# Softmax weights of a pre-LN attention block: wide transposes replaced by a narrow turn and a 0/1 matmul

**Profiler page.** One profiled execution on the slowest core, in us unless ns is written; L12 is line 12 of the kernel. 1 busy time (PEld: TensorE's weight loads), 2 busy tenths in 40 slices (PEclk: granted clock), 3 DMA queues, 4 the chain that ended last, 5 costly groups with the idle time before them and its releaser, 6 DMA issues.

```text
span 425.4 us, 9067 instructions
## 1 busy us (share of the span) xinstructions
PE 394.9 (93%) x3022; PEld 359.8 (85%) x3022; DVE 347.7 (82%) x878; ACT 306.0 (72%) x600; POOL 306.1 (72%) x314
## 2 busy tenths in 40 slices
PE   1849699999999999999999999999999999999886
PEld 0636498989899898989899898989899998988785
DVE  3697978888888888888889888888889886886965
ACT  1647859778786969788786969788786869575330
POOL 2165365978788896978787896969787896955542
PEclk9988889999999999999999999999999999999999
DMA  6600002050504032040505031140505020202022
GB/s 210 270 7 2 1 8 93 15 186 2 197 2 194 5 114 85 37 160 0 197 0 197 0 128 69 49 148 0 197 0 197 0 100 2 99 2 96 4 101 99
DMA packets 6230, 34.82 MB, mean 82 GB/s; under 512 B 896, under 2 KB 1856, under 8 KB 2368
## 3 DMA queue, kind: packets, MB, share of 16 engines
q1 hardware_dynamic: 5584, 33.95, 21.0%
q10 hardware_dynamic: 624, 0.59, 0.5%
HBM read 17.76 MB, written 16.78 MB: 81 GB/s over the span
## 4 chain that ended last, share of the span: by engine, by line
PE 85%; DVE 6%; DMA 3%; issue 1%; ACT 1%; SPq 1%; POOL 1%; DVEq 0%; ACTq 0%; POOLq 0%
PE acc L910 43%; PE acc L899 19%; PE stage L861 12%; PE spread L861 7%; PE logit L947 4%; DMA x_tok<-in_L_attn_x_dram 3%; DVE ln_stats L587 1%; DVE u_ch L674 1%; DVE w_sq L647 1%; PE logit L861 1%; DVE u_lo L680 1%; DVE x1t_lo L539 1%; ACT u_hi L410 0%; PE logit L963 0%; DVE x L704 0%
## 5 line engine op out<-in xcount | busy, mean ns | idle before, releaser
L315 POOL TENSOR_TENSOR x<-x,z_scaled 128x512 f32<-128x512 f32 x60 | 78.0, 1315 | 16.2 <-ACT z_scaled L420 16.1
L308 POOL TENSOR_TENSOR u_lo<-u_ch,u_hi 128x1024 fp32r<-128x1024 f32 x29 | 69.8, 2406 | 16.4 <-ACT u_hi L410 16.0
L374 POOL TENSOR_TENSOR x_tok<-x_tok,bias 128x2048 f32<-128x2048 f32 x16 | 73.7, 4605 | 0.0
L392 ACT ACTIVATE x1t_hi<-stage 128x1024 fp32r<-128x1024 f32 x31 | 31.9, 1029 | 43.3 <-PE stage L861 43.3
L441 ACT ACTIVATE xn<-x_tok,ln_rstd 128x256 f32<-128x256 f32 x124 | 53.0, 507 | 6.0 <-POOL ln_rstd L333 6.0
L910 PE MATMUL acc<-wo_hi,u_hi 128*128 128x256 f32 x256 | 54.0, 293 | 2.5 <-DVE u_lo L680 1.5
L320 POOL TENSOR_TENSOR ln_m<-ln_stats 128x8 f32<-128x8 f32 (+1 forms) x33 | 7.0, 212 | 68.4 <-DVE ln_stats L713 41.7
L910 PE MATMUL acc<-wf_hi,x1t_hi 128*128 128x256 f32 x256 | 55.4, 298 | 0.1
L647 DVE SCALAR_TENSOR_TENSOR w_sq<-w_sq,spread 128x1024 f32<-128x1024 f32 x32 | 39.0, 1220 | 20.0 <-PE spread L861 20.0
L333 POOL TENSOR_TENSOR ln_rstd<-ln_var,neg_half 128x8 f32<-128x8 f32 (+1 forms) x33 | 53.3, 1615 | 2.6
L910 PE MATMUL acc<-wo_hi,u_lo 128*128 128x256 f32 x256 | 52.2, 286 | 0.0
(11 more groups left out here) (93 smaller groups left out, 958.3 us busy)
## 6 DMA issues: line engine op xcount, KB each, us to landing
x_tok<-in_L_attn_x_dram SPq DMA_DIRECT2D x15, 1024.0 KB, 5.5
out_dram<-x SPq DMA_DIRECT2D x15, 1024.0 KB, 4.2
x_tok<-in_L_attn_x_dram SPq DMA_DIRECT2D x2, 512.0 KB, 6.2
out_dram<-x SPq DMA_DIRECT2D x2, 512.0 KB, 2.6
raw_q<-in_L_attn_W_qkv_dram ACTq DMA_DIRECT2D x1, 256.0 KB, 5.8
raw_o<-in_L_attn_W_out_dram SPq DMA_DIRECT2D x1, 256.0 KB, 7.8
raw_f<-in_L_ffn_weight_dram ACTq DMA_DIRECT2D x1, 256.0 KB, 8.0
bias<-in_L_attn_b_out_dram SPq DMA_DIRECT2D x1, 128.0 KB
```

The source lines that it names most:

```text
L308: nc.gpsimd.tensor_tensor(u_lo[:, c], u_ch[:, c], u_hi[:, c].bitcast(F32), ALU.subtract).then_inc(u_lo_ready, 1)
L315: nc.gpsimd.tensor_tensor(x1[:, q, pair], x1[:, q, pair], z_scaled[:, pair], ALU.add).then_inc(out_ready, 1)
L374: nc.gpsimd.tensor_tensor(x_tok[:, slot], x_tok[:, slot], bias[:].unsqueeze(1).to_broadcast([P, TILES, D]), ALU.add).then_inc(biased, 1)
```

**Old kernel.**

| what | value |
|---|---|
| time, median of 3 runs | 424.53 us (424.49 to 425.15) |
| profiled execution, span | 425.4 us |
| PE busy, share of span | 394.9 us, 93% |
| DVE busy | 347.7 us, 82% |
| ACT, POOL busy | 306.0 us and 306.1 us, 72% each |
| PE busy from 100 to 300 us | 200.0 of 200.0 us, granted clock 1.00 |
| PE share of the chain that ended last | 85% |
| ACT `logit_sb<-logit` 128x256 (L448), mean, from 100 to 350 us | 384 ns |
| ACT read of an accumulator (L402), mean, same stretch | 198 ns |
| DVE `pi_tiles` (L639), mean, same stretch | 380 ns |
| DVE op on 128x128 (L620, L633), mean, same stretch | 292 and 291 ns |

**Computes.**

```python
w = (layernorm(x) @ W_qkv.T).reshape(B, N, h, d).transpose(0, 2, 1, 3)
norm = jnp.sqrt(jnp.sum(w * w, axis=-2, keepdims=True))
w_normed = w / jnp.maximum(norm, 1e-12)
logits = jnp.sum(w_normed * w_normed, axis=-1) * temp[None, :, :]
Pi = jax.nn.softmax(logits, axis=1)                     # over the heads
Pi_n = Pi / (jnp.sum(Pi, axis=-1, keepdims=True) + 1e-08)
dots = jnp.einsum('bhn,bhnd->bhd', Pi_n, w * w)[:, :, None, :]
attn = 1.0 / (1.0 + dots)
out = -(w * Pi[..., None]) * attn
x = x + out.transpose(0, 2, 1, 3).reshape(B, N, D) @ W_out.T + b_out
x = x + ffn(layernorm(x))     # one 256x256 product with a folded low-rank term
```

**Patch.** The scaled softmax weights stay in PSUM (`expd`). ScalarE copies them to a high fp32r part, VectorE subtracts it to get a low part, and both stand side by side as 32 columns for each token tile in `pi_pair`. TensorE turns them with two 128x128 transposes into the first half of the bank `logit`, ScalarE copies the 128x256 result to `pi_rows` (fp32r) and sums its rows. Then `spread` is written by four matmuls with 256 moving columns each for each half of the channels, whose stationary matrices (`widen`) hold 0 and 1 and are built once at the start. The sums over tokens come from two one-column matmuls on `pi_rowsum`, in place of one matmul on `pi_tiles` and two masked sums on VectorE.

```diff
-            def widen_pi(b, c):
-
-                reach(act, spread_done, CH * (b - 1) + c + 1)
-                reach(act, pi_ready, b + 1)
-                heads = pi[:, :, c * HC:(c + 1) * HC]
-                nc.scalar.activation(pi_wide[:, c].rearrange("p t (h e) -> p t h e", e=DH),
-                                     heads.unsqueeze(3).to_broadcast([P, TILES, HC, DH]),
-                                     ACT.Copy).then_inc(pi_wide_ready, 1)
+            def pi_high(b):
+
+                reach(act, pi_rows_done, b)
+                reach(act, pi_ready, b + 1)
+                nc.scalar.activation(pi_pair[:, :, 0], expd, ACT.Copy).then_inc(pi_hi_ready, 1)
+
+            def save_pi_rows(b):
+
+                reach(act, spread_done, CH * b)
+                reach(act, pi_rows_done, b + 1)
+                nc.scalar.activation(pi_rows[:], logit_rows, ACT.Copy,
+                                     accum_out=pi_rowsum[:]).then_inc(pi_rows_ready, 1)
...
                 if there(i):
-                    widen_pi(i, 0)
-                    widen_pi(i, 1)
+                    pi_high(i)
                 if there(i + 2):
                     normalise(i + 2, s % 2, (s + 2) % RING, 0)
+                if there(i):
+                    save_pi_rows(i)
...
+            def widen_weights():
+
+                dve.wait_ge(consts_ready, 1)
+                nc.vector.tensor_reduce(head_sel[:], ident[:].rearrange("p (g h) -> p h g", h=H), AX.X,
+                                        ALU.add).then_inc(f_chain, 1)
+                nc.vector.tensor_reduce(strip_sel[:], ident[:].rearrange("p (j w) -> p j w", w=STRIP), AX.X,
+                                        ALU.add).then_inc(f_chain, 1)
+                dve.wait_ge(f_chain, CH + 3)
+                nc.vector.tensor_copy(widen_all[:].rearrange("p c (h e) -> p c h e", e=DH),
+                                      head_sel[:].rearrange("p (c h) -> p c h", c=CH).unsqueeze(3)
+                                      .to_broadcast([P, CH, HC, DH])).then_inc(widen_ready, 1)
+                dve.wait_ge(f_chain, CH + 4)
+                dve.wait_ge(widen_ready, 1)
+                for j in range(STRIPS):
+                    nc.vector.tensor_scalar(widen[:, j], widen_all[:], strip_sel[:, j:j + 1], None,
+                                            ALU.mult).then_inc(widen_ready, 1)
...
-                nc.vector.tensor_tensor(pi[:], expd, exp_inv[:].unsqueeze(2).to_broadcast([P, TILES, H]),
-                                        ALU.mult).then_inc(soft_chain, 1)
-
-            def softmax_tiles(b):
-
-                reach(dve, soft_chain, 4 * b + 4)
-                nc.vector.tensor_reduce(pi_tiles[:], pi[:].rearrange("p t h -> p h t"), AX.X,
-                                        ALU.add).then_inc(pi_ready, 1)
+                nc.vector.tensor_tensor(expd, expd, exp_inv[:].unsqueeze(2).to_broadcast([P, TILES, H]),
+                                        ALU.mult).then_inc(pi_ready, 1)
+
+            def softmax_low(b):
+
+                reach(dve, pi_hi_ready, b + 1)
+                nc.vector.tensor_tensor(pi_pair[:, :, 1], expd, pi_pair[:, :, 0].bitcast(F32),
+                                        ALU.subtract).then_inc(pi_lo_ready, 1)
...
-                if c == 0:
-
-                    for e in range(CH):
-                        nc.vector.scalar_tensor_tensor(out=own_pi[:, e], in0=pi_sum[:, e * HC:(e + 1) * HC], scalar=1.0,
-                                                       in1=head_mask[:], op0=ALU.mult, op1=ALU.mult,
-                                                       accum_out=pi_tot[:, e:e + 1]).then_inc(attn_chain, 1)
...
                     residual(i - 1, (s - 1) % RING, k)
+                    if k == 0:
+                        softmax_low(i)
...
                 for c in range(CH):
-                    quarters = w_sq[:, q, c].rearrange("p (k j n) -> p j k n", j=STRIPS, n=P)
                     for j in range(STRIPS):
-                        ins = nc.tensor.matmul(logit_rows[j * STRIP:(j + 1) * STRIP], coef[:, c], quarters[:, j],
+                        ins = nc.tensor.matmul(logit_rows[j * STRIP:(j + 1) * STRIP], coef[:, c],
+                                               w_sq[:, q, c, j * QT * P:(j + 1) * QT * P],
                                                start=(c == 0), stop=(c == CH - 1))
...
+            def pi_to_rows(b):
+
+                reach(pe, pi_lo_ready, b + 1)
+                for k in range(QT):
+                    ins = transpose(logit[:, k * P:(k + 1) * P],
+                                    pi_pair[:, k * STRIPS:(k + 1) * STRIPS].bitcast(F32).rearrange("p j l h -> p (j l h)"))
+                ins.then_inc(pi_rows_done, 1)
+
             def spread_pi(b, c):
 
                 reach(pe, u_ready, CH * b + c)
                 if c == 0:
-                    reach(pe, pi_ready, b + 1)
-                    nc.tensor.matmul(pi_sum, ones[:], pi_tiles[:], start=True, stop=True)
-                reach(pe, pi_wide_ready, CH * b + c + 1)
-                for t in range(TILES):
-                    ins = transpose(spread[:, t * P:(t + 1) * P], pi_wide[:, c, t])
+                    reach(pe, pi_rows_ready, b + 1)
+                    for e in range(CH):
+                        nc.tensor.matmul(pi_tot[:, e:e + 1], widen_all[:, e], pi_rowsum[:], start=True, stop=True)
+                for j in range(STRIPS):
+                    ins = nc.tensor.matmul(spread[:, j * QT * P:(j + 1) * QT * P], widen[:, j, c], pi_rows[:],
+                                           start=True, stop=True)
                 ins.then_inc(spread_done, 1)
...
                 for k in range(PAIRS):
+                    if k == PAIRS - 1:
+                        pi_to_rows(i)
                     project_y(i - 1, k)
                 spread_pi(i, 0)
```

More of the change, by code:

```diff
@@ L82, in preln_block @@
         spread_halves = spread[:].rearrange("p (c n) -> p c n", c=CH)
-        pi_sum = logit[:, 0:H]
-        pi_tot = logit[:, H:H + CH]
+        pi_tot = logit[:, QT * P:QT * P + CH]
         ones = sb("ones", [P, P])
@@ L134, in preln_block @@
         exp_inv = sb("exp_inv", [P, TILES])
[L135 to L138, removed]
+        pi_pair = sb("pi_pair", [P, TILES, 2, H], F32R)
+        pi_rows = sb("pi_rows", [P, QT * P], F32R)
+        pi_rowsum = sb("pi_rowsum", [P, 1])
+        head_sel = sb("head_sel", [P, H])
+        strip_sel = sb("strip_sel", [P, STRIPS])
+        widen_all = sb("widen_all", [P, CH, P])
+        widen = sb("widen", [P, STRIPS, CH, P], F32R)
         dots = sb("dots", [P, CH])
@@ L187, in preln_block @@
         pi_ready = sem("pi_ready")
-        pi_wide_ready = sem("pi_wide_ready")
+        pi_hi_ready = sem("pi_hi_ready")
+        pi_lo_ready = sem("pi_lo_ready")
+        pi_rows_done = sem("pi_rows_done")
+        pi_rows_ready = sem("pi_rows_ready")
+        widen_ready = sem("widen_ready")
         spread_done = sem("spread_done")
@@ L471, in _ @@
             staged_hi(xt_staged, 4, half(xt_hi, 1), xt_hi_ready)
-            widen_pi(0, 0)
+            pi_high(0)
             save_w(1, 1, 1)
-            widen_pi(0, 1)
+            save_pi_rows(0)
             save_w(1, 1, 2)
@@ L484, in _ @@
             staged_hi(xt_staged, 6, half(xt_hi, 1), xt_hi_ready)
-            widen_pi(1, 0)
-            widen_pi(1, 1)
+            pi_high(1)
             normalise(3, 1, 3, 0)
+            save_pi_rows(1)
             def step(i, s):
@@ L618, in softmax_shift @@
             def softmax_shift(b):
-                reach(dve, soft_chain, 4 * b + 1)
+                reach(dve, soft_chain, 3 * b + 1)
                 nc.vector.tensor_tensor(shifted[:], logits, top[:].unsqueeze(2).to_broadcast([P, TILES, H]),
@@ L627, in softmax_inverse @@
             def softmax_inverse(b):
-                reach(dve, soft_chain, 4 * b + 2)
+                reach(dve, soft_chain, 3 * b + 2)
                 nc.vector.reciprocal(exp_inv[:], exp_sum[:]).then_inc(soft_chain, 1)
             def softmax_scale(b):
-                reach(dve, soft_chain, 4 * b + 3)
-                nc.vector.tensor_tensor(pi[:], expd, exp_inv[:].unsqueeze(2).to_broadcast([P, TILES, H]),
-                                        ALU.mult).then_inc(soft_chain, 1)
-            def softmax_tiles(b):
-                reach(dve, soft_chain, 4 * b + 4)
-                nc.vector.tensor_reduce(pi_tiles[:], pi[:].rearrange("p t h -> p h t"), AX.X,
-                                        ALU.add).then_inc(pi_ready, 1)
+                reach(dve, soft_chain, 3 * b + 3)
+                nc.vector.tensor_tensor(expd, expd, exp_inv[:].unsqueeze(2).to_broadcast([P, TILES, H]),
[4 more added lines that the diff above has]
+                                        ALU.subtract).then_inc(pi_lo_ready, 1)
             def attention_sums(b, q, c):
@@ L649, in attention_sums @@
                                                accum_out=dots[:, col]).then_inc(attn_chain, 1)
-                if c == 0:
```

(23 more changed lines are left out.)

**Predicted.** The prediction took TensorE to bound the steady state: 424.5 us less 6.7 of saved TensorE work, plus 2 of waiting and 1 in the lead-in, gave 420.8 us, range 417.3 to 423.7.

**Effect.** The edit cost 1.2% of the run time.

The changed kernel takes 429.41 us (median of 4 runs, 428.33 to 432.23) against 424.51 us (424.29 to 425.15) before, a ratio of 1.0117 with a 95% interval of 1.0088 to 1.0146. It is slower by 1.2%, a small loss but clear of the noise, and the time lies above the upper end of the forecast range (423.7 us).

What follows compares the result with a forecast made beforehand.

Steps and rivals of the forecast that it cites:

- TensorE's wait for the row copy: Steady steps: row copy follows the normalising copies, so TensorE waits perhaps 0.15 us a sequence, 2 us in all.
- TensorE's saved work: Steady steps: 1.92 us removed from TensorE, 1.44 added; 0.48 us saved per sequence, about 6.7 us over some 14.
- The lead-in: Before the steady steps: the longer way to the spreading, with building the matrices on VectorE, costs about 1 us more.
- The strongest way to a slower kernel: Every step: GpSimd's chain sets normalising copies, row copy 0.6 us late; lead-in 2 us longer; about 426.5 us; slower 0.11.

Runs made afterwards that it cites:

- second trace of the kernel before: The kernel before, run again unchanged for another trace: 424.93 us measured, span 423.2 us, mean clock 0.990.
- first trace of before: The kernel before, unchanged, as traced originally: span 425.4 us, mean clock 0.984, two stretches at half clock in the lead-in.

**Why the prediction was wrong.**

The forecast was 420.8 us from 424.5, that is, shorter steps by 0.33 us each; the kernel came out at 429.4. TensorE was indeed what bound the steady state before, and the change did take work from it. What failed is the idea that the step then follows TensorE.

**The main cause: the new row copy closed a loop through several engines, and TensorE's saved time is hardly part of it.** It costs 23.95 - 23.52 = 0.43 us a step, 5.2 us over twelve steps, measured by taking the loop out. That outweighs the 12 x 0.30 = 3.6 us that TensorE's lighter work then gives; a longer lead-in adds 2.5 us and the end 0.5, together the 4.6 us by which the traced execution is longer than the second trace of the kernel before (427.8 against 423.2 us). In the change, ScalarE copies the turned weights behind its four normalising copies, these wait for GpSimd's roots, these for GpSimd's results before them, these for ScalarE's scaled copies, and these for the projections, which follow the spread that waits for the row copy. The timeline of the kernel after shows one full turn; from 181.25 to 188.3 us TensorE is at work on this spread and the projections, and in the rows left out further on the same engines work without a pause:

```profile
181.25 0.58 PE L999 MATMUL logit<-pi_rowsum,widen_all 128*128 128x1 f32 x4 [0.18 <-ACT pi_rows L440]
...
188.33 0.60 ACT L408 ACTIVATE w_sq<-acc 128x512 f32<-128x512 f32 x1 [0.17 <-PE acc L926]
...
191.39 1.72 ACT L451 ACTIVATE xn<-x_tok,ln_rstd 128x256 f32<-128x256 f32 x4
192.99 0.84 ACT L426 ACTIVATE z_scaled<-acc,ln_rstd 128x256 f32<-128x256 f32 x2
...
193.91 1.29 POOL L321 TENSOR_TENSOR x<-x,z_scaled 128x512 f32<-128x512 f32 x1 [0.96 <-ACT z_scaled L426]
195.16 2.41 POOL L314 TENSOR_TENSOR u_lo<-u_ch,u_hi 128x1024 fp32r<-128x1024 f32 x1
...
197.52 2.54 POOL L321 TENSOR_TENSOR x<-x,z_scaled 128x512 f32<-128x512 f32 x2
...
201.31 1.65 POOL L339 TENSOR_TENSOR ln_rstd<-ln_var,neg_half 128x8 f32<-128x8 f32 x1
...
203.00 1.71 ACT L451 ACTIVATE xn<-x_tok,ln_rstd 128x256 f32<-128x256 f32 x4 [2.48 <-POOL ln_rstd L339]
204.62 0.36 ACT L440 ACTIVATE pi_rows<-logit 128x256 fp32r<-128x256 f32 x1
```

From 181.25 to the next such matmul at 205.21 us is the whole step, 23.96 us. No engine in it is full: GpSimd is busy in 83% of the time. Three runs bear it out. With the turn earlier and the row copy ahead of the normalising copies, the step fell from 23.95 to 23.52 us, the wait went, and the kernel took 426.25 us. With one more instruction of 1.64 us on GpSimd in each repeated step of the changed kernel, the step grew by 1.58 us where the clock held (468.11 us in all, the clock halved for a while in eleven steps). With the same instruction and the row copy ahead the step grew by nothing (425.51 us). "TensorE: Matmul & The Clock Gate" in the Trainium skill, section "Architectural detail: the array is 16× 32×32, not 1× 128×128", says that ScalarE and VectorE take their instructions strictly in order; the trace agrees: the turned rows are in PSUM by about 203.5 us, and the row copy starts at 204.62, behind copies that it has nothing to do with.

Point by point:

- *TensorE's wait for the row copy, foreseen at 0.15 us a step.* This step of the argument failed. It measured 0.37 us. The release time was read from the trace before and compared with TensorE's position there, as if both would move independently. Around a loop they don't. Of the time that TensorE saves, 0.39 us lies in the second spread of a step (0.87 before, 0.48 after), which runs beside the loop; on the loop, the first spread with the matmuls for the sums still takes 1.00 us, from 1.04. So the time saved beside the loop comes back as waiting.
- *TensorE's saved work, foreseen at 0.48 us a step.* Right in direction, too large. From start to start the two spreads take 0.56 + 0.48 = 1.04 us, not 0.96, and the two one-column matmuls 0.44, not 0.26; the two transposes cost 0.2 us, near the 0.22 forecast. That leaves 0.24 us. The one-column matmuls were priced by the 16-column one of the trace before. That one does take 0.14 us from start to start (203.57 to 203.71), but a one-column matmul took 0.18 even in full flow and 0.22 behind the wait; why it takes longer than the wider one is not shown. Without the wait the step is 0.30 us shorter than before. So a step loses 0.37 and gains 0.24: +0.13 us, 1.6 us over twelve steps, where the forecast had a gain of 6.7 - 2 = 4.7 us.
- *The lead-in, foreseen at +1 us.* It measured +2.5 us, more than half of the whole loss of 4.6 us of span. Between the logits' turns of sequences 0 and 1 lie 16.60 us in place of 13.66. From the first of them to the logits of sequence 1 TensorE needs 12.97 us in place of 11.73 (+1.24): it stands idle for the low part of the weights (1.27 us) and for the row copy (0.56). The other 1.70 us come behind it: the same matmuls and transposes up to the second turn take 3.63 us in place of 1.93, since the granted clock from 46 to 56 us was 0.66 in place of 1.00. With the row copy ahead and the matrices built earlier, making the low part of sequence 0 right behind its softmax brought the first spread 0.93 us forward; the median went from 424.7 to 423.4 us, with intervals that overlap. The build of the matrices, which the forecast had charged, costs nothing: built earlier it gave nothing that shows (429.2 us), and added to the kernel before it left the lead-in as it was.
- *The end of the kernel was left out, so its cost stood at nothing.* With no next sequence to fill the gap, TensorE waits 0.71 us for the last row copy; the stretch from the last turn of the logits on is 0.78 us longer, of which the stretch ahead of it gives back 0.27.
- *The strongest way to a slower kernel* was named as GpSimd setting the normalising copies, with a row copy 0.6 us late and 426.5 us. The mechanism was the right one and had too small a chance. If 0.6 us late means 0.6 us of waiting, its own terms add up to 424.5 - 6.7 + 14 x 0.6 + 2 = 428.2 us, not 426.5. That this lies near the measured time is partly luck: the waiting (0.37 us measured) and the saved work (0.24 in place of 0.48) were both too large, and the errors nearly cancel, at 0.12 us lost a step against 0.13 measured. Its lead-in of 2 us was near (2.5).

What stays open is how much of the lead-in's stretch at half clock is the change's doing. TensorE's granted clock dropped between 46 and 56 us in six of seven traces of kernels with the change, and in one of three with the old spreading; in the seventh of the changed kernels it had dropped earlier (mean 0.89 between the logits' turns of sequences 0 and 1, against 1.00 in the second trace of before). That fits a longer idle time just ahead of it, but no run varied the clock alone. Not all of the loss is the clock's: one run of the changed kernel had a mean granted clock of 0.992, above the 0.990 of the second trace of before, and its span was 426.6 us, still 3.4 us longer. The change in medians (4.9 us) is larger than that against the first trace of before (2.4 us), as that trace had such a stretch too.

**What to carry to other kernels.**

Before a new copy is put into an engine's list, ask what the instruction ahead of it waits for: behind work that waits for a third engine, a copy of 0.4 us can make a loop that sets the whole step, with every engine under 100%. In a step bound by one full engine, write down for each new dependency the path from its producer round to itself, and compare its length with the step; less work on the full engine helps only down to that length. And price the lead-in and the end apart from the steps: there, no other sequence's work hides a longer path of small hops.

**What the runs showed of the hardware.**

- A short wait that returns in each step can halve TensorE's clock nearly each time. With one more GpSimd instruction in each repeated step of the changed kernel, TensorE waited 1.8 us a step; eleven of the twelve steps then had a stretch at the lower level (1.2 GHz), and each lost 1.6 us by it, nearly as much as the wait itself (468.1 us in place of an expected 449). The twelfth waited as long, 1.81 us, and kept the full clock. With 0.37 us of waiting the clock never fell in the repeated steps. The Trainium skill, "TensorE: Matmul & The Clock Gate", section "HAM oscillation — how this bites in real kernels", describes a loop whose idle gaps throttle TensorE anew in every iteration; this kernel agrees in kind, with gaps of 1.8 us.
- A few instructions added ahead of a loop can cost more than their work. Seven VectorE instructions added to the kernel before, in the lead-in and hidden there, made it 11.7 us slower: in two of the twelve repeated steps, four steps apart in a loop whose body is four steps, VectorE stood 4.5 us in front of an instruction, and an instruction queue moved 20 packets, not 10. "Runtime: NRT & Kernel Launch" in the Trainium skill, section "Instruction fetch mechanics", says that a taken branch to a target outside the loaded window makes the engine fetch that page by DMA before it goes on. That the added instructions moved the loop so that its jump back needed such a fetch is the likely reading and is not shown; no run here moved the loop alone.
- Two matmuls of one column cost 0.44 us from start to start when TensorE had just waited, and 0.36 us in full flow; four with 256 columns cost 0.48 us. A matmul with one column is not nearly free: two of them cost about as much as three of the wide ones, in float32 against fp32r.
